# Scattering tokens in blocks of 112 indices instead of 107, with one start-up wait narrowed, logits ahead of the next turn, and a bank of its own for row numbers

## The chip, the cores and the metric

One core of a Trainium2 chip runs the whole kernel. The number that counts is the device time in microseconds (us). The engines are TensorE (PE in the profile; PEld is its weight load), VectorE (DVE), ScalarE (ACT), GpSimd (POOL) and SyncE (SP), which issues plain transfers; GpSimd issues the indirect ones, that write or read rows of a tensor in HBM by a list of row numbers.

## The reference

A tensor x of 4 x 1024 tokens with 128 features goes through three residual steps: a mixture of experts, causal attention, and the same mixture of experts again.

```python
def _L0_ffn_ref(x, expert_sel, keys, values):      # 64 experts, the best 4 for each token
    logits = xf @ expert_sel.T
    sel = jax.nn.sigmoid(logits)
    sel_val, sel_idx = jax.lax.top_k(sel, 4)
    gates = zeros.at[arange(N)[:, None], sel_idx].set(sel_val)
    h = jnp.einsum('nd,kde->nke', xf, keys)
    scores = jax.nn.relu(h) * gates[:, :, None]
    out = jnp.einsum('nke,kev->nv', scores, values)
x = x + 0.5 * _L0_ffn_ref(_layernorm(x), expert_sel, keys, values)
x = x + _L0_attn_ref(_layernorm(x), Wq, bq, Wk, bk, Wv, bv)
x = x + 0.5 * _L0_ffn_ref(_layernorm(x), expert_sel, keys, values)
```

## The kernel before

The 4096 tokens are 32 tiles of 128 (`NT`), in two halves of `HT` = 16; four tiles are a chunk (`CH`), so that a half has `RC` = 4 chunks. Each mixture of experts is routed by halves (four "routes", r = 0 to 3): normalise, transpose ("turn"), multiply with the selection matrix ("logits"), pick the four best experts of each token, sort copies of the tokens by expert into a tensor in HBM (`sorted_in`), run the experts over tiles of the sorted rows, and gather the results (`sorted_out`) back.

Routes 1 to 3 scatter each tile with four indirect transfers of 128 rows, one for each chosen expert (line 543, `scatter`). Route 0, that only this change touches, works otherwise. For each tile the copies of one expert are put into blocks of `XROWS` = 3 rows, so that one index moves 3 x 128 fp32 numbers, 1.5 KB. A tile needs at most `XB` = 213 blocks. They are split in two transfers of `XH` indices (line 529, `scatter_blocks`); `XN` = 2 `XH` is the number of blocks for which the work tiles have columns. Block numbers that no expert owns go to a dump behind the sorted rows. `SLOTS` and `NGR` follow from `XB`, not from `XH`.

The start of route 0 (all in `route_blocks` of each engine) does the four chunks of the first half: SP loads x by chunks, DVE computes statistics (`spread`), ACT two functions of them (`inverse_spread`), DVE `shifts`, ACT the normalised rows (`part_rows`), PE the turn, ACT a copy of it to `nT`, PE the logits, and DVE `take`, `pick` and `mark_twice` (`route_chunk`). DVE then counts blocks and prepares `x_row`, `x_shift` and others.

The loop over the 16 tiles follows. For tile t DVE makes `own(t)` (which expert owns which block column), PE `see(t)` (how many of a tile's tokens are up to each one, copied by ACT in `see_out`), PE `rank_blocks(t)` (a product of the two, and two small products for the row numbers, `x_pos_place`), DVE `hot(t)` (a comparison with `x_keys`, 128 x 3 `XN`, which gives three selection matrices, and an addition that gives the row numbers `x_pos`), PE `rows_of(t, a)` (three products that collect the rows of block half a in a PSUM bank), ACT `rows_out(t, a)` (a copy of them to `x_block`), and POOL the scatter. `x_block` is a ring of `X_RING` = 5 tiles: ACT's copy for tile t waits until the two scatters of tile t - 5 have landed (line 1117). Between the tiles the engines do the first steps of route 1: DVE a chunk of it at t = 5, 8, 11 and 14, statistics at 6 and 9 (those of its first two chunks are done in the start), shifts at 7 and 10; PE a turn at t = 2, 5, 8, 11 and logits at 3, 6, 9, 12; ACT the functions, the rows and the copy at t = 6, 9 / 1, 4, 7, 10 / 2, 5, 8, 11.

After the loop `route(1)` on PE and DVE computes the slots of the second half's tokens, and POOL starts `scatter(1)`. `experts(0)` runs on input tiles that SP loads when all block scatters have landed (`scatter_done(0)`, line 422); DVE copies the weights of the expert of each tile (line 1683), PE turns the tile (line 757) and multiplies (lines 770 and 781). `experts(1)` follows and needs `scatter(1)`.

SP's own queue holds, in program order: the loads of x for the first six chunks, 9 fills of 1 MB with zeros of the first half's `sorted_in` (the loads of the attention weights behind the second one), x for the last two chunks, keys and values of experts 0 to 31, 8 fills for the second half, keys and values of experts 32 to 63, and then the input tiles.

Semaphores order all of it by hand; every engine's program is a fixed list.

Of the kernel before, what the change touches and what calls it, by code (L numbers as in the profile page):

```python
# [20 lines left out]
def moe_attention_macaron_kernel(nc, x, Wq, bq, Wk, bk, Wv, bv, expert_sel, keys, values, out):  # L21
# [20 lines left out]
    XH = -(-XB // 2)  # L42
# [34 lines left out]
    with ctx:  # L77
# [119 lines left out]
        x_ahead = early(X1, P // 2).bitcast(bf16)  # L197
        mask_x = early(X1 + P // 2, E * HT).bitcast(bf16).rearrange("p (t a e) -> p t a e", a=2, e=E)
# [9 lines left out]
        ones_x = early(X2 + 16 * HT, P)  # L208
        later_e = early(X2 + 16 * HT + P, E)[0:E, :].bitcast(bf16)
# [36 lines left out]
        def x_pos_place(s):  # L246
            return bank67[0:XH, s % 2, XN:XN + 2]

# [9 lines left out]
        def logits_place(r, c):  # L258
            if r < HALVES:
                return bank23[:, c % 2, :]  # L260
            return (bank45, bank67)[c % 2][:, 1, :]
# [84 lines left out]
        x_rows_ready = sem("x_rows_ready")  # L346
        x_pos_mm = sem("x_pos_mm")
        x_hot_ready = sem("x_hot_ready")
# [40 lines left out]
        def _(sp):  # L389
# [10 lines left out]
            for c in range(RC + 2):  # L400
                load_x(c)
            sp.wait_ge(zero_ready, 1)
            rows = P * zero.shape[1] // D
            for h in range(HALVES):
# [6 lines left out]
                if h == 0:  # L411
                    for c in range(RC + 2, NT // CH):
                        load_x(c)
# [74 lines left out]
        def _(gp):  # L488
            me = SelfSync(gp, pool_self)
            me.did(nc.gpsimd.memset(ident[:, :], 0.0))  # L490
# [19 lines left out]
            nc.gpsimd.memset(eps_c[:, :], EPS).then_inc(const_ready, 1)  # L510
# [78 lines left out]
        def _(pe):  # L589
# [68 lines left out]
            def route_blocks():  # L658
                pe.wait_ge(const_ready, 19)
                for c in range(RC + 1):  # L660
                    if c < RC:
                        route_turn(0, c)
# [3 lines left out]
                    if c >= 1:  # L666
                        route_logits(0, c - 1)
# [12 lines left out]
                rank_blocks(1)  # L680
                for t in range(HT):
# [4 lines left out]
                    if t + 2 < HT:  # L686
                        rank_blocks(t + 2)
                    if t == HT - 3:
# [6 lines left out]
                    if t % 3 == 0 and 1 <= t // 3 <= RC:  # L695
                        route_logits(1, t // 3 - 1)
# [9 lines left out]
            def rank_blocks(t):  # L706
                pe.wait_ge(x_seen_ready, t + 1)
                pe.wait_ge(x_own_ready, t + 1)
                if t >= 2:
                    pe.wait_ge(x_hot_ready, t - 1)  # L710
                    pe.wait_ge(x_pos_ready, t - 1)
                nc.tensor.matmul(x_rank_place(t), x_seen[t % 3], x_own[t % 2], start=True, stop=True)
                if t == 0:
                    pe.wait_ge(x_rows_ready, 1)
                for a in range(2):
# [261 lines left out]
        def _(act):  # L977
            nc.scalar.preload_act_table_set("natural_log_exp_and_others")
            act.dma_start(w_in[0:E, 3, :], expert_sel).then_inc(sel_loaded, 16)
            act.wait_ge(const_ready, 19)  # L980
# [88 lines left out]
            def route_blocks():  # L1069
                for c in range(RC + 2):  # L1070
                    if c < RC:
                        inverse_spread(c, c % 2)
                    if 1 <= c <= RC:
                        act.wait_ge(shift_ready, c)
                        part_rows(c - 1, (c - 1) % 2, (c - 1) * CH, range(CH // 2))
                    if c == 1:
                        part_rows(0, 0, 0, range(CH // 2, CH)).then_inc(normed, 1)
                        sel_out()
                    if c >= 2:
                        copy_turned(c - 2, c % 2, turned_place(0, c - 2))  # L1080
                    if 2 <= c <= RC:
                        part_rows(c - 1, (c - 1) % 2, (c - 1) * CH, range(CH // 2, CH)).then_inc(normed, 1)
                for c in range(2):
                    inverse_spread(ROUTE_BASE[1] + c, c % 2)
# [3 lines left out]
                for t in range(HT):  # L1088
# [5 lines left out]
                    if c < RC:  # L1094
                        if part == 0 and c >= 2:
# [9 lines left out]
            def see_out(t):  # L1105
# [3 lines left out]
                if t >= 3:  # L1109
                    act.wait_ge(x_pos_mm, t - 2)  # L1110
# [137 lines left out]
        def _(dve):  # L1248
# [145 lines left out]
            def route_blocks():  # L1394
# [6 lines left out]
                for s in range(RC + 4):  # L1401
# [5 lines left out]
                    if s == 2:  # L1407
                        dve.wait_ge(const_ready, 19)
# [18 lines left out]
                    if s >= 4:  # L1427
                        c = s - 4
                        route_chunk(0, c).then_inc(x_marked, 1)
                        if c < 2:  # L1430
                            dve.wait_ge(x_in[RC + c], 16)
# [462 lines left out]
```

## Time and profile before

| | us |
|---|---|
| median of 3 runs (lowest, highest) | 723.6 (719.52, 727.38) |
| the profiled execution, its own time | 725.86 |
| its span in the profile | 724.0 |

| engine | busy us | share of the span |
|---|---|---|
| PE | 567.7 | 78% |
| PEld | 509.8 | 70% |
| POOL | 469.5 | 65% |
| DVE | 401.9 | 56% |
| ACT | 363.9 | 50% |

How to read the rows below: a row of the timeline has the start in us, the length in us, the engine, the line of the kernel, the operation, what is written and read, and in square brackets how long the engine idled before it and what ended that. SPq is the queue of transfers that SP issues. A timeline row can stand for several equal instructions (x6), and its length is then that of all. A row of the chain of waits has start, length and what it was; "DMA" in it is the time in which a transfer was on its way. A single line's view gives for its instructions the least, the median and the greatest duration in ns, and for its transfers the time from issue to landing.

### The profile page before, as it was taken

The page shows a single profiled execution, that of the slowest core. Times are in us where ns is not written, and L with a number is a line of the kernel's source. Part 1 is how long each engine was busy: PE and PEld are TensorE (multiplying, and loading weights), DVE is VectorE, ACT ScalarE, POOL GpSimd, SP SyncE. Part 2 cuts the span into 40 slices and gives each one's busy share as a digit, 9 for nine tenths or more (in the row PEclk, how much of TensorE's full clock was granted, in tenths as well). Part 3 has the DMA queues.
Part 4 walks back from the last instruction along what each step waited for, and adds up shares of the span by engine and source line. Part 5 has one row for each costly group of instructions (what it writes and reads, how often), then busy time and mean ns, then how long its engine had stood idle before and what let it go on. Part 6 is the DMA issues. An engine that isn't in the chain of part 4 may idle for free.

```text
span 724.0 us, 15662 instructions
## 1 busy us (share of the span) xinstructions
PE 567.7 (78%) x4216; PEld 509.8 (70%) x4217; DVE 401.9 (56%) x1840; ACT 363.9 (50%) x746; POOL 469.5 (65%) x462
## 2 busy tenths in 40 slices
PE   2590566329999899976879557985899999999977
PEld 2490565229989899964567435764699898998877
DVE  6862159333359245454576894557645725565482
ACT  5250223107767677657455255555475556766600
POOL 3064478877774177777776757776377772777772
PEclk9995568559999999998999779998799999999989
DMA  8999964678989688852221101111587656999795
GB/s 320 386 322 365 207 130 62 65 163 249 287 253 273 211 270 288 265 183 67 54 53 48 48 30 51 52 55 50 169 284 245 216 180 210 259 280 296 199 329 182
DMA packets 112696, 138.61 MB, mean 191 GB/s; under 512 B 29376, under 2 KB 72960, under 8 KB 110464
## 3 DMA queue, kind: packets, MB, share of 16 engines
q1 hardware_dynamic: 79472, 98.85, 42.7%
q0 software_dynamic: 32512, 38.00, 21.1%
q10 hardware_dynamic: 656, 1.08, 0.4%
q8 instruction: 27, 0.44, 0.3%
q14 instruction: 29, 0.24, 0.1%
HBM read 65.31 MB, written 72.37 MB: 190 GB/s over the span
## 4 chain that ended last, share of the span: by engine, by line
PE 50%; POOL 13%; DMA 12%; DVE 11%; issue 9%; ACT 4%; DVEq 0%; ACTq 0%; POOLq 0%
PE bank L770 13%; PE bank L781 12%; POOL yg L560 10%; DMA sorted_in<-yg,work 9%; PE bank L757 6%; PE bank L856 4%; POOL sorted_in L529 4%; PE bank L908 3%; PE bank L931 3%; DVE res L1658 2%; PE bank L921 2%; DVE stats L1270 1%; PE bank L725 1%; DVE left L1294 1%; PE bank L622 1%
## 5 line engine op out<-in xcount | busy, mean ns | idle before, releaser
L560 POOL DMA_INDIRECT yg<-sorted_out,pos x192 | 184.8, 962 | 95.1 <-issue 95.1
L543 POOL DMA_INDIRECT sorted_in<-xln,pos x192 | 188.7, 983 | 77.8 <-issue 57.3
L1683 DVE COPY wk<-keys_sb 128x128 f32 x528 | 91.8, 251 | 115.9 <-PE bank L770 94.5
L770 PE MATMUL bank<-sxT,wk 128*128 128x128 f32 x1056 | 142.6, 279 | 6.4 <-ACT sxT L1127 5.6
L781 PE MATMUL bank<-vals_sb,hT 128*128 x1056 | 140.8, 277 | 0.0
L770 PEld LDWEIGHTS bank<-sxT,wk 128*128 128x128 f32 x1056 | 130.3, 194 | 8.9 <-ACT sxT L1127 7.1
L781 PEld LDWEIGHTS bank<-vals_sb,hT 128*128 128x128 f32 x1056 | 129.4, 193 | 0.6
L529 POOL DMA_INDIRECT sorted_in<-yg,work x32 | 75.2, 2351 | 63.0 <-issue 41.1
L1141 ACT COPY yout<-bank 128x512 f32<-128x512 f32 x132 | 77.4, 586 | 54.2 <-PE bank L781 32.6
L1127 ACT COPY sxT<-bank 128x512 f32<-128x512 f32 x132 | 77.8, 590 | 41.6 <-PE bank L757 40.7
L1133 ACT ACTIVATE hT<-bank 128x512 f32<-128x512 f32 x132 | 79.2, 600 | 35.3 <-PE bank L770 34.2
L757 PE MATMUL bank<-ident,xin 128*128 128x128 f32 x528 | 82.3, 281 | 18.4 <-DMA xin<-sorted_in 17.0
L1658 DVE SCALAR_TENSOR_TENSOR res<-yg,gate,res (+1 forms) x192 | 53.3, 348 | 48.3 <-DMA yg<-sorted_out,pos 48.3
L757 PEld LDWEIGHTS bank<-ident,xin 128*128 128x128 f32 x528 | 63.4, 145 | 22.4 <-issue 20.0
L725 PE MATMUL bank<-xln,work 128*107 128x128 f32 x192 | 35.6, 348 | 38.3 <-ACT yg L1118 38.3
L725 PEld LDWEIGHTS bank<-xln,work 128*107 128x107 f32 x192 | 31.4, 231 | 39.7 <-issue 39.3
L1118 ACT COPY yg<-bank 107x384 f32<-107x384 f32 x32 | 15.0, 478 | 70.4 <-DMA sorted_in<-yg,work 61.7
L610 PE MATMUL bank<-ident,xln 128*128 128x128 f32 x96 | 20.2, 348 | 36.0 <-ACT xln L1001 22.6
L610 PEld LDWEIGHTS bank<-ident,xln 128*128 128x128 f32 x96 | 13.6, 176 | 38.9 <-ACT xln L1001 25.6
L908 PE MATMUL bank<-work 128*128 128x512 f32 (+3 forms) x96 | 37.6, 504 | 3.4 <-DVE xin L1750 1.8
L931 PE MATMUL bank<-xin,work 128*128 128x128 f32 x288 | 37.2, 275 | 0.0
L1211 ACT COPY work<-bank 128x128 f32<-128x128 f32 (+7 forms) x32 | 20.4, 636 | 31.0 <-PE bank L921 31.0
(225 smaller groups left out, 791.5 us busy)
## 6 DMA issues: line engine op xcount, KB each, us to landing
xin<-sorted_in SPq DMA_DIRECT2D x132, 256.0 KB
sorted_out<-yout SPq DMA_DIRECT2D x128, 256.0 KB
sorted_in<-work SPq DMA_DIRECT2D x17, 1024.0 KB, 12.6
sorted_in<-xln,pos POOLq DMA_INDIRECT x192, 2.2
yg<-sorted_out,pos POOLq DMA_INDIRECT x192
res<-in_L_attn_x_dram SPq DMA_DIRECT2D x8, 256.0 KB, 6.0
out_dram<-res SPq DMA_DIRECT2D x8, 256.0 KB, 4.0
sorted_out<-yout ACTq DMA_DIRECT2D x4, 256.0 KB
```

Of the source, the lines that this page charges most:

```text
L529: nc.gpsimd.indirect_dma_start(out=Xs[0], out_offset=bass.IndirectOffsetOnAxis(ap=x_pos[0:XH, t, a:a + 1], axis=0), in_=x_block[0:XH, t % ...
L543: nc.gpsimd.indirect_dma_start(out=Xs[h], out_offset=bass.IndirectOffsetOnAxis(ap=pos[:, t, k:k + 1], axis=0), in_=xln[:, t, :], in_offset ...
L560: nc.gpsimd.indirect_dma_start(out=yg[:, m % YR, k, :], out_offset=None, in_=Ys[h], in_offset=bass.IndirectOffsetOnAxis(ap=pos[:, h * HT + ...
L725: last = nc.tensor.matmul(bank45[0:XH, a, j * D:(j + 1) * D], x_hot[t % 2][:, j, a * XH:(a + 1) * XH], xln[:, t, :], start=True, stop=True)
L757: last = nc.tensor.transpose(bank01[:, s, q * P:(q + 1) * P], xin[:, u, q, :], ident[:, :])
L770: last = nc.tensor.matmul(bank23[:, s, q * P:(q + 1) * P], wk[:, u, q, :], sxT[:, s, q * P:(q + 1) * P], start=True, stop=True)
L781: last = nc.tensor.matmul(bank45[:, s, q * D:(q + 1) * D], hT[:, s, q * P:(q + 1) * P], vals_sb[:, bass.ds(e, 1), :].rearrange("p o d -> p ...
L1127: nc.scalar.copy(sxT[:, u % 2, :], bank01[:, u % 2, :]).then_inc(sxT_ready, 1)
L1133: nc.scalar.activation(hT[:, (u + 1) % 2, :], bank23[:, (u + 1) % 2, :], ACT.Relu).then_inc(h_ready, 1)
L1141: nc.scalar.copy(yout[:, u % 2, :, :].rearrange("p q d -> p (q d)"), bank45[:, u % 2, :]).then_inc(y_ready, 1)
L1658: ins = nc.vector.scalar_tensor_tensor(tile_of(res, at), row, gate[:, bass.ds(at, 1), k:k + 1].rearrange("p o d -> p (o d)"), tile_of(res, ...
L1683: last = nc.vector.tensor_copy(wk[:, s, q, :], keys_sb[:, bass.ds(e, 1), :].rearrange("p o d -> p (o d)"))
```

## The change

`XH` becomes the half of `XB` rounded up to a multiple of 16: 112 instead of 107, and `XN` 224 instead of 214. The work tiles move to make place.

The constant that ACT's first function needs, `eps_c`, is set first on POOL and has a semaphore of its own, `eps_ready`; ACT no longer waits for all 19 constants (PE and DVE wait for the 18 others). In the start PE does the logits of a chunk ahead of the turn of the next one, and ACT's order of steps follows that. The statistics and shifts of route 1's first two chunks leave the start and go to t = 0, 3 and 1, 4 of the loop, and the loads of x for these chunks go behind the first nine fills. The small products for row numbers get their own place in the second bank of `bank23`, all 16 tiles side by side, and a function of their own, `place_blocks_of`; `rank_blocks` signals `x_rank_mm` when the rank product alone is done, and that is what `hot` and `see_out` wait for. DVE's addition becomes `position(t)`, in iteration t, behind `hot(t + 1)`. As the logits of both halves would meet the row numbers in that bank, route 1's logits all use its first bank, with a wait for the read of the chunk before.

```diff
@@ -39,7 +39,7 @@
     XROWS = 3
     XB = (P * TOP + E * (XROWS - 1)) // XROWS
-    XH = -(-XB // 2)
+    XH = -(-XB // (2 * 16)) * 16
     XN = 2 * XH
...
@@ -244,7 +244,7 @@
 
         def x_pos_place(s):
-            return bank67[0:XH, s % 2, XN:XN + 2]
+            return bank23[0:XH, 1, 2 * s:2 * s + 2]
 
@@ -257,7 +257,7 @@
         def logits_place(r, c):
             if r < HALVES:
-                return bank23[:, c % 2, :]
+                return bank23[:, 0 if r else c % 2, :]
             return (bank45, bank67)[c % 2][:, 1, :]
...
@@ -397,7 +399,7 @@
                 sp.dma_start(bv_r[:, :], bv.rearrange("(o d) -> o d", o=1).to_broadcast([P, D])).then_inc(w_loaded, 16)
 
-            for c in range(RC + 2):
+            for c in range(RC):
                 load_x(c)
@@ -409,7 +411,7 @@
                         load_weights()
                 if h == 0:
-                    for c in range(RC + 2, NT // CH):
+                    for c in range(RC, NT // CH):
                         load_x(c)
@@ -487,6 +489,7 @@
         def _(gp):
             me = SelfSync(gp, pool_self)
+            nc.gpsimd.memset(eps_c[:, :], EPS).then_inc(eps_ready, 1)
             me.did(nc.gpsimd.memset(ident[:, :], 0.0))
...
@@ -656,15 +658,13 @@
 
             def route_blocks():
-                pe.wait_ge(const_ready, 19)
-                for c in range(RC + 1):
-                    if c < RC:
-                        route_turn(0, c)
+                pe.wait_ge(const_ready, 18)
+                for c in range(RC):
+                    route_turn(0, c)
                     if c == 0:
                         turn_sel()
                         pe.wait_ge(sel_ready, 1)
-                    if c >= 1:
-                        route_logits(0, c - 1)
+                    route_logits(0, c)
 
@@ -678,6 +678,7 @@
                 see(2)
                 rank_blocks(1)
+                place_blocks_of(0)
                 for t in range(HT):
@@ -685,6 +686,8 @@
                     if t + 2 < HT:
                         rank_blocks(t + 2)
+                    if t + 1 < HT:
+                        place_blocks_of(t + 1)
                     if t == HT - 3:
@@ -693,6 +696,7 @@
                         route_turn(1, t // 3)
                     if t % 3 == 0 and 1 <= t // 3 <= RC:
+                        pe.wait_ge(logits_out, RC + t // 3 - 1)
                         route_logits(1, t // 3 - 1)
@@ -708,10 +712,13 @@
                 if t >= 2:
                     pe.wait_ge(x_hot_ready, t - 1)
-                    pe.wait_ge(x_pos_ready, t - 1)
-                nc.tensor.matmul(x_rank_place(t), x_seen[t % 3], x_own[t % 2], start=True, stop=True)
+                nc.tensor.matmul(x_rank_place(t), x_seen[t % 3], x_own[t % 2], start=True, stop=True).then_inc(x_rank_mm, 1)
+
+            def place_blocks_of(t):
                 if t == 0:
                     pe.wait_ge(x_rows_ready, 1)
+                else:
+                    pe.wait_ge(x_pos_ready, t)
                 for a in range(2):
@@ -977,7 +984,7 @@
             nc.scalar.preload_act_table_set("natural_log_exp_and_others")
             act.dma_start(w_in[0:E, 3, :], expert_sel).then_inc(sel_loaded, 16)
-            act.wait_ge(const_ready, 19)
+            act.wait_ge(eps_ready, 1)
 
@@ -1067,21 +1074,26 @@
 
             def route_blocks():
-                for c in range(RC + 2):
-                    if c < RC:
-                        inverse_spread(c, c % 2)
-                    if 1 <= c <= RC:
-                        act.wait_ge(shift_ready, c)
-                        part_rows(c - 1, (c - 1) % 2, (c - 1) * CH, range(CH // 2))
+                def rows(c, part):
+                    act.wait_ge(shift_ready, c + 1)
+                    return part_rows(c, c % 2, c * CH, part)
+
+                for c in range(RC):
+                    inverse_spread(c, c % 2)
                     if c == 1:
-                        part_rows(0, 0, 0, range(CH // 2, CH)).then_inc(normed, 1)
+                        rows(0, range(CH)).then_inc(normed, 1)
                         sel_out()
-                    if c >= 2:
-                        copy_turned(c - 2, c % 2, turned_place(0, c - 2))
-                    if 2 <= c <= RC:
-                        part_rows(c - 1, (c - 1) % 2, (c - 1) * CH, range(CH // 2, CH)).then_inc(normed, 1)
-                for c in range(2):
-                    inverse_spread(ROUTE_BASE[1] + c, c % 2)
+                        copy_turned(0, 0, turned_place(0, 0))
+                    elif c == 2:
+                        rows(1, range(CH)).then_inc(normed, 1)
+                    elif c == 3:
+                        rows(2, range(CH // 2))
+                        copy_turned(1, 1, turned_place(0, 1))
+                        rows(2, range(CH // 2, CH)).then_inc(normed, 1)
+                rows(RC - 1, range(CH // 2))
+                copy_turned(RC - 2, RC % 2, turned_place(0, RC - 2))
+                rows(RC - 1, range(CH // 2, CH)).then_inc(normed, 1)
+                copy_turned(RC - 1, (RC - 1) % 2, turned_place(0, RC - 1))
                 see_out(0)
@@ -1092,7 +1104,7 @@
                     c, part = t // 3, t % 3
                     if c < RC:
-                        if part == 0 and c >= 2:
+                        if part == 0:
                             inverse_spread(ROUTE_BASE[1] + c, c % 2)
@@ -1107,7 +1119,7 @@
                     act.wait_ge(x_shifts_ready, 1)
                 if t >= 3:
-                    act.wait_ge(x_pos_mm, t - 2)
+                    act.wait_ge(x_rank_mm, t - 2)
                 nc.scalar.activation(x_seen[t % 3], x_seen_place, ACT.Identity, bias=x_shift[:, t:t + 1],
@@ -1405,7 +1417,7 @@
                         shifts(ROUTE_BASE[0] + s - 1, (s - 1) % 2)
                     if s == 2:
-                        dve.wait_ge(const_ready, 19)
+                        dve.wait_ge(const_ready, 18)
                         nc.vector.memset(lg[:, :, E:E + TOP], NONE)
@@ -1427,9 +1439,6 @@
                         c = s - 4
                         route_chunk(0, c).then_inc(x_marked, 1)
-                        if c < 2:
-                            dve.wait_ge(x_in[RC + c], 16)
-                            spread(ROUTE_BASE[1] + c, c % 2, HT + c * CH)
 
@@ -1448,9 +1457,6 @@
                 dve.wait_ge(x_numbered, 1)
                 me.did(nc.vector.tensor_tensor(x_first, x_cum, x_num[:, 0:HT], ALU.subtract))
-                for c in range(2):
-                    shifts(ROUTE_BASE[1] + c, c)
-
                 me.wait()
@@ -1472,6 +1478,7 @@
                     if t + 1 < HT:
                         hot(t + 1)
+                    position(t)
                     if t == 0:
@@ -1479,11 +1486,11 @@
                         dve.wait_ge(x_owner_mm, 1)
                         nc.vector.tensor_scalar(owner[0:1, 0, :], x_owner_place, float(E - 1), None, ALU.min).then_inc(owner_ready, 1)
-                    if t in (6, 9):
+                    if t in (0, 3, 6, 9):
                         c = t // 3
                         dve.wait_ge(x_in[RC + c], 16)
                         spread(ROUTE_BASE[1] + c, c % 2, HT + c * CH)
-                    if t in (7, 10):
+                    if t in (1, 4, 7, 10):
                         shifts(ROUTE_BASE[1] + t // 3, t // 3 % 2)
@@ -1497,11 +1504,14 @@
 
             def hot(t):
-                dve.wait_ge(x_pos_mm, t + 1)
+                dve.wait_ge(x_rank_mm, t + 1)
                 if t >= 2:
...
                 nc.vector.tensor_tensor(x_hot[t % 2], x_rank_place(t).unsqueeze(1).to_broadcast([P, XROWS, XN]), x_keys,
                                         ALU.is_equal).then_inc(x_hot_ready, 1)
+
+            def position(t):
+                dve.wait_ge(x_pos_mm, t + 1)
                 nc.vector.tensor_tensor(x_pos[0:XH, t, :], x_pos_place(t), x_dump_p[0:XH, t, :], ALU.add).then_inc(x_pos_ready, 1)
```

## Rows read from the trace of the kernel before

**Rows 1.** Page, costliest groups: what, count | busy us, mean ns | idle before, releaser

```profile
L1118 ACT COPY yg<-bank 107x384 f32<-107x384 f32 x32 | 15.0, 478 | 70.4 <-DMA sorted_in<-yg,work 61.7
```

**Rows 2.** Chain of waits of the first 170 us: start us, us, what

```profile
58.86 39.63 DMA sorted_in<-yg,work
...
99.04 13.88 DMA sorted_in<-yg,work
...
142.43 12.61 DMA sorted_in<-yg,work
```

**Rows 3.** Line 529, the block scatters: duration, and issue to landing

```profile
L529 POOL DMA_INDIRECT sorted_in<-yg,work x32: 2277/2281/4284, 40.6 to 142.4; - x32
...
DMA to landing us min/median/max: 8.8/17.4/39.6
```

**Rows 4.** Line 572, the gathers near the end, same view

```profile
L572 POOL DMA_INDIRECT vals_sb<-sorted_out,restart x16: 940/946/948, 687.5 to 706.6; - x16
...
DMA to landing us min/median/max: 4.1/6.1/7.3
```

**Rows 5.** Line 543, the ordinary scatters, same view

```profile
DMA to landing us min/median/max: 2.2/2.2/3.4
```

**Rows 6.** Stretches: start:end, length, PE, PEld, DVE, ACT, POOL busy, PE clock, DMA share, GB/s

```profile
40.00:100.00 60.00, 26.99 (x192) 26.07 (x192) 24.61 (x78) 16.53 (x42) 35.39 (x16) 0.73 1.02 285
102.00:124.00 22.00, 15.51 (x106) 14.97 (x105) 14.95 (x44) 8.22 (x21) 19.56 (x9) 0.81 0.49 54
```

**Rows 7.** Timeline of PE and DVE in the loop

```profile
40.91 0.89 PE L725 MATMUL bank<-xln,work 128*107 128x128 f32 x6
...
50.78 0.88 PE L725 MATMUL bank<-xln,work 128*107 128x128 f32 x6
...
51.77 0.41 DVE L1279 TENSOR_SCALAR lg<-bank 128x256 f32<-128x256 f32 x1
...
55.98 0.32 DVE L1497 TENSOR_SCALAR work<-work 128x214 f32<-128x214 f32 x1
...
57.02 0.86 DVE L1270 BATCH_NORM_STATS2 stats<-res 128x6 f32<-128x128 f32 x4
...
58.66 0.33 DVE L1497 TENSOR_SCALAR work<-work 128x214 f32<-128x214 f32 x1
```

**Rows 8.** Timeline of the start

```profile
17.55 0.42 DVE L1279 TENSOR_SCALAR lg<-bank 128x256 f32<-128x256 f32 x1 [2.25 <-PE bank L622]
...
30.67 0.43 DVE L1303 TENSOR_SCALAR work<-left 128x512 bf16<-128x512 f32 x1
...
35.99 0.83 DVE L1503 TENSOR_TENSOR work<-bank,work 128x642 f32<-128x642 f32 x1 [0.97 <-PE bank L716]
...
37.31 0.95 PE L725 MATMUL bank<-xln,work 128*107 128x128 f32 x3
```

**Rows 9.** Page, GB/s in 40 equal slices of the span

```profile
GB/s 320 386 322 365 207 130 62 65 163 249 287 253 273 211 270 288 265 183 67 54 53 48 48 30 51 52 55 50 169 284 245 216 180 210 259 280 296 199 329 182
```

**Rows 10.** Line 1300, DVE's mark: duration

```profile
L1300 DVE TENSOR_SCALAR mask<-left x12: 380/416/1677, 54.4 to 504.9; 128x256 bf16<-128x256 f32 x12
```

**Rows 11.** Timeline from the last mark to the first experts' products

```profile
124.82 2.27 DVE L1347 TENSOR_TENSOR_SCAN runs<-restart,mask 128x1024 bf16<-128x1024 bf16 x1
...
135.74 0.15 DVE L1352 TENSOR_SCALAR cnt_i<-bank 64x1 int32<-64x1 f32 x1 [8.65 <-PE bank L635]
...
145.95 0.98 POOL L543 DMA_INDIRECT sorted_in<-xln,pos  x1 [1.24 <-DVE pos L1322]
...
150.53 1.17 DVE L1683 COPY wk<-keys_sb 128x128 f32 x8 [2.61 <-issue]
...
159.97 2.04 PE L770 MATMUL bank<-sxT,wk 128*128 128x128 f32 x8
```

**Rows 12.** Timeline of POOL, the last scatter of the second half

```profile
226.86 0.96 POOL L543 DMA_INDIRECT sorted_in<-xln,pos  x1 [0.30 <-issue]
```

**Rows 13.** Busy time in stretches, the experts of the first half

```profile
163.00:240.00 77.00, 77.00 (x673) 74.80 (x672) 40.76 (x237) 55.43 (x100) 49.57 (x51) 1.00 0.83 256
```

More of the change, by code:

```diff
@@ L196, in moe_attention_macaron_kernel @@
         X1 = X0 + (XROWS + 1) * XN
-        x_ahead = early(X1, P // 2).bitcast(bf16)
-        mask_x = early(X1 + P // 2, E * HT).bitcast(bf16).rearrange("p (t a e) -> p t a e", a=2, e=E)
+        mask_x = early(X1, E * HT).bitcast(bf16).rearrange("p (t a e) -> p t a e", a=2, e=E)
         X2 = 4 * S + 4 * D
@@ L208, in moe_attention_macaron_kernel @@
         ones_x = early(X2 + 16 * HT, P)
+        x_ahead = early(X2 + 16 * HT + P + E, P // 2).bitcast(bf16)
         later_e = early(X2 + 16 * HT + P, E)[0:E, :].bitcast(bf16)
@@ L346, in moe_attention_macaron_kernel @@
         x_rows_ready = sem("x_rows_ready")
+        x_rank_mm = sem("x_rank_mm")
         x_pos_mm = sem("x_pos_mm")
+        eps_ready = sem("eps_ready")
         x_hot_ready = sem("x_hot_ready")
@@ L509, in _ @@
             nc.gpsimd.memset(tile_rows[:, :], float(P)).then_inc(const_ready, 1)
-            nc.gpsimd.memset(eps_c[:, :], EPS).then_inc(const_ready, 1)
             nc.gpsimd.memset(two_c[:, :], 2.0).then_inc(const_ready, 1)
```

## The prediction

> **What bounds the kernel now.** I read the page first: its costliest groups, then the chain of waits, then single lines. The group of ScalarE's copies of finished blocks stands out: 15 us of work, and ahead of it 70.4 us of idling that is put down to the scatter of those blocks [rows 1]. The chain says when: a transfer released it after 39.6 us and again after 13.9 us, and the last one took 12.6 us to land, at 155.04 [rows 2]. So the first 160 us, a fifth of the span, are held by 32 scatters of 107 rows of 1.5 KB.
>
> Then the lines themselves. One such scatter occupies POOL for 2281 ns and lands after 17.4 us in the median, 39.6 at worst [rows 3]; ScalarE's wait is for a place in their ring of five tiles. The gather near the end moves 128 rows of 3.5 KB, 2.8 times the bytes, with 946 ns on POOL and 6.1 us to landing [rows 4]; the ordinary scatters, 128 rows of 512 B, land in 2.2 us [rows 5]. Neither the number of rows nor the bytes explain 2281 ns and 17.4 us; what is left is the count itself. The stretches of time agree: from 102 to 124 the block scatters are alone in the queues, and the DMA engines are busy at 0.49 while moving 54 GB/s; from 40 to 100, where they share them with the bulk transfers, it is 1.02 and 285 GB/s [rows 6]. Per unit of busy share that is 110 against 279 GB/s. I take it that a 107-row transfer isn't divided over the engines as a 128-row one is (few engines carry its rows one after the other, and POOL writes more for it), and that 112 rows, seven for each of 16, is.
>
> Where nothing stalls, the stage runs far faster than POOL's 2.28 + 0.30 us per half tile: from tile 1 (40.91) to tile 5 (50.78) PE needs 9.87 us for four tiles, one turn and one logits among them [rows 7]. So PE and DVE are the next bound, not POOL.
>
> **The change, part by part.** *112 indices.* Bytes rise by 4.7%, the comparison of 642 columns to 672, the rank matmul from 214 to 224 columns: on DVE's 0.83 us [rows 8] some 0.04, over 16 tiles 0.6 us; I take 1 us for all of it. POOL's time for one: nearest row 0.95 us, as its number of rows is also divisible by 16 [rows 4]; the other end is 2.39 us (2.28 x 112/107), none below 0.85. With 0.95 and 0.30 between, 32 cost 40 us instead of 83. Landing: between the 2.2 us for 64 KB and the 6.1 us for 448 KB [rows 4, 5]; for 168 KB some 3.3 us, and up to twice that while bulk transfers take turns with it. The ring gives about 12 us before a copy has to wait, so nearly all of the 70.4 us goes.
>
> *ACT waits for one constant.* Its first instruction needs DVE's variance anyway, which is the work that covers POOL's constants. Nothing; if the cover were gone, a fraction of a microsecond.
>
> *Logits ahead of the next turn; two spreads out of the start, two shifts with them.* DVE's first reading of logits starts at 17.55 and its last mark ends at 31.10 [rows 8]. Between its chunks stood two spreads of 1.64 us each (57.02 to 58.66 is one) [rows 7]; without them 3.3 us go, and the earlier logits are needed for DVE to use that. Bounds 1 and 5 us; 3.3 taken. What is moved: DVE does both spreads in tiles 0 and 3, ACT their two activations each there. At those places DVE has 2.5 us a tile and 1.04 of work (55.98 to 57.02), so 1.64 fits.
>
> *Loads of x 4 and 5 behind nine fills.* SP's queue has then some 11 MB ahead of x 4, and the page's first slices move 320 to 386 GB/s [rows 9]: landed 29 to 35 us in. DVE asks for it in tile 0, behind its comparison for tile 1, at about 36. Nothing taken, 0 to 3 us for the range; the comparisons of tile 2 stand behind that wait.
>
> *Own bank for row numbers, own semaphore for ranks.* DVE's first comparison waited 0.97 us for the place matmuls [rows 8]; 0.6 of it goes. Against it stands a new order: the place matmuls of tile t+1 now wait for DVE's addition of tile t, so a late DVE holds PE for both. Also the addition for tile 15 now stands behind the last chunk of the second half, so its two scatters are issued some 3 us later relative to the copies. PE's new wait ahead of the second half's logits is for a read by DVE one chunk earlier, long done.
>
> **The sum for the stage.** First rows matmul: 37.31 - 3.3 - 0.6, with wider operations, about 34. Tiles 0 to 13: 14 x 2.47 = 34.6, and 1.1 because the first took 3.60 (37.31 to 40.91) [rows 7, 8]. Each chunk of the second half took DVE 4.2 us (51.77 to 55.98) [rows 7], but its mark takes 0.42 in the median and 1.68 where it runs beside POOL's 2.28 us instruction [rows 10]; with a short one about 3.0. A tile with a chunk is then 4.0 for DVE against 2.47: 1.6 over, and by the new order up to 3; I take 2, three times, 6 us. The last chunk ends at 34 + 35.7 + 6 + 4 = 80, and 2 for DVE's remaining stalls: 82.
>
> A rule bears on those stalls. Several plain DVE operations show two lengths, as the mark does [rows 10]. The Trainium skill, "SBUF — State Buffer", section "Who interferes with whom", says that VectorE in its two-port modes and GpSimd take one port pair in turn, and that the second is blocked for the whole instruction. By it shorter POOL instructions shorten DVE's worst stall, and the trace agrees (1.68 - 0.42 us is less than 2.28); by it alone the same total occupation would be spread over half the time, and my 2 us of stalls would be 6, for 674.
>
> After the last chunk: before, the scan began at 124.82, and DVE's first weight copy at 150.53, with 8.65 us of waiting for PE between, which was waiting for copies [rows 11]. Without these it is 17.1 us. So the first weight copy at 82 + 0.6 + 17.1 = 99.7 and experts' first products at about 101. The other path: bulk transfers. Up to 100, 17.1 MB were moved in 60 us [rows 6]; the 16 scatters that came later add 2.8 MB. 20 MB at 348 GB/s (mean of the page's first four slices [rows 9]) end at 97.5, at 285 GB/s at 110. The first input tiles queue behind them: 100 taken, and 3 us for their flight and for transposing them, which took 4.9 us when nothing was queued (155.04 to 159.97 [rows 2, 11]): 103. The later path counts: 159.97 - 103 = 57 us.
>
> What is late next: the scatter of the second half. It began at 145.95, 12.5 us of DVE's own work behind the scan [rows 11], so now at about 95; 64 scatters took 80.9 us to the last [rows 12], so they land at about 179. Experts of the first half run 77 of 77 us on PE [rows 13], from 103 to 183, and SP asks for the second half some 7 us ahead of their end: 2 us lost. Later stages move as a block. 57 - 2 = 55 us. The profiled execution's 725.9 gives 671; the median stands 2.3 us below it, which gives 669, and 1 us for wider operations: **670**.
>
> **Rivals.** *Likely (0.70): as worked out*, own range 658 to 682.
>
> *Loads bind longer (0.10).* Scatters now take engine time early and vals' second half is last in the queue. At the 285 GB/s of rows 6 the bulk ends at 110 and products start at 113: gain 47 - 1, so 678. For it: a busy share of 1.02 all that time. Against: the part of that share that moved little should go.
>
> *The pace holds, not the landing (0.12).* If 112 rows land quickly but POOL still takes 2.28 us, 32 x 2.58 = 83 us run from 37 to 120, landed 124, products at 129: gain 31, 692. PE at half clock would do the same: tiles of 3.6 us instead of 2.47 add some 17 us to the loop, gain 38, 687. For it: the granted clock falls wherever PE idles. Against: 946 ns with even more bytes.
>
> *Slower (0.05): 112 isn't divided either.* Place: each of 32 scatters, on POOL and on its one path. It decides if the count needs a power of two, say; 128 is the only good count in the trace. POOL + 32 x 0.11 = 3.4 us, landings + 4.7% of the 70.4 us waited = 3.3, the later numbers of tile 15 + 3, less 3 at the start which the ring's wait swallows: 731.
>
> *No change (0.03).* The Trainium skill, "DMA: Bandwidth & Descriptors", section on why a DMA counts by 16, has the general rule that the outer size's divisors up to 16 set the engines, 1 for 107 and 16 for 112; but also an exception, measured for direct copies issued by GpSimd: the rows rounded up per engine, so 107 would already be on all 16. By the rule the gain is the 670 above; by the exception nothing but the start is won, and that is swallowed: 722. As mechanism of this kernel: transfers that are slow for being many, against the 2.2 us of rows 5 in the same queue; the 2281 ns of rows 3 speak for the rule.
>
> **Numbers.** 670; of 0.90 for the first two and part of the third the range is 658 to 693, which takes in POOL's upper bound and the half clock and leaves out the slower and unchanged cases. A measurement of this kernel tells about 1% from no change. Faster by over 1%: 0.92; within 1%: 0.03; slower: 0.05.
>
> **What would show it.** Right: the scatters of blocks at about 0.95 us on POOL, landing at 3 to 6 us; ScalarE's copies waiting for matmuls and not for transfers; last block scatter issued at about 84; the first product at 101 to 106, and all after it as long as before. Wrong: POOL's line still above 2 us; landings above 12; products held until 110 or more by input tiles; a gap at the change from first to second experts above 3 us, that would give back the gain; a granted clock near 0.5 through the loop.

## The result, and the profile after

The changed kernel takes 669.78 us (median of four runs, 665.46 to 670.07) against 724.87 us for the kernel before in the same comparison: a ratio of 0.9235, with a 95% interval of 0.9169 to 0.9301. The forecast was 670, in a range of 658 to 693. The profiled execution took 669.53 us with a span of 667.8, 56.2 us less than the 724.0 before.

The block scatters have line 531 now. This is that line's view; it answers to [rows 3]:

```profile
L531 POOL DMA_INDIRECT sorted_in<-yg,work x32: 937/942/2092, 36.6 to 82.3; - x32
...
  ACT yg L1130: 4.2, 1
...
DMA to landing us min/median/max: 5.9/9.0/17.9
```

POOL's instruction fell from 2281 to 942 ns, the median landing from 17.4 to 9.0 us, and ScalarE waited once for the ring, 4.2 us, where the transfers had accounted for 61.7 us of its 70.4 us [rows 1]. The first lies at 36.6 and the last at 82.3, against 40.6 and 142.4.

What follows in the timeline answers to [rows 7, 8, 11 to 13]: first the loop, with DVE's mark in it, then the stretch up to the experts' first products, then the second half's last scatter and its first input tile.

```profile
33.52 1.60 PE L732 MATMUL bank<-xln,work 128*112 128x128 f32 x6
...
36.97 0.89 PE L732 MATMUL bank<-xln,work 128*112 128x128 f32 x6
...
47.00 0.89 PE L732 MATMUL bank<-xln,work 128*112 128x128 f32 x6
...
50.76 0.39 DVE L1312 TENSOR_SCALAR mask<-left 128x256 bf16<-128x256 f32 x1
...
55.77 0.89 PE L732 MATMUL bank<-xln,work 128*112 128x128 f32 x6
...
76.47 2.27 DVE L1359 TENSOR_TENSOR_SCAN runs<-restart,mask 128x1024 bf16<-128x1024 bf16 x1
...
81.06 0.15 DVE L1364 TENSOR_SCALAR cnt_i<-bank 64x1 int32<-64x1 f32 x1 [2.32 <-PE bank L637]
...
88.68 0.98 POOL L545 DMA_INDIRECT sorted_in<-xln,pos  x1 [5.45 <-DVE pos L1334]
...
91.54 1.29 DVE L1693 COPY wk<-keys_sb 128x128 f32 x8 [0.87 <-issue]
...
103.87 1.97 PE L764 MATMUL bank<-ident,xin 128*128 128x128 f32 x8 [17.85 <-DMA xin<-sorted_in]
...
105.63 2.08 PE L777 MATMUL bank<-sxT,wk 128*128 128x128 f32 x8
...
169.54 0.95 POOL L545 DMA_INDIRECT sorted_in<-xln,pos  x1 [0.30 <-issue]
...
190.53 0.63 PE L764 MATMUL bank<-ident,xin 128*128 128x128 f32 x4 [1.32 <-issue]
```

The experts' first product moved from 159.97 to 105.63, by 54.3 us. That is the whole gain of the span but for 2 us. DVE has its first weights at 91.54, and PE then waits for input tiles to 103.87. The chain of waits says with what the new stretch is filled:

```profile
38.45 9.46 SPq L409
...
58.50 33.61 SPq L418
92.11 0.05 issue
92.30 11.43 DMA xin<-sorted_in
103.73 0.14 issue
103.87 1.97 PE bank L764 x8
```

L409 is SP's fills and L418 its load of values: SP was held for 33.6 us while issuing the latter, and the first input tile took 11.4 us behind it. So the stage's bound has passed from the block scatters to SP's bulk transfers. Two stretches of the same profile (columns as in [rows 6]) show the DMA engines busy throughout, at five times the 54 GB/s that the block scatters moved alone:

```profile
80.00:90.00 10.00, 4.27 (x12) 1.46 (x12) 6.11 (x31) 1.50 (x6) 2.90 (x4) 0.53 0.96 306
90.00:100.00 10.00, 0.00 (x0) 0.00 (x0) 3.12 (x20) 0.00 (x0) 7.70 (x8) 0.50 0.92 282
```

### The profile page after: what moved, and what is told of

Read it like the earlier page. It is cut to its first block, busy times and chain, and to the rows that moved or that the text cites. A ratio compares the mean times of both kernels' runs of the same rounds, so it can differ in the third digit from the quotient of the medians.

```text
span 667.8 us, 15648 instructions
## 1 busy us (share of the span) xinstructions
PE 556.5 (83%) x4216; PEld 498.5 (75%) x4217; DVE 387.3 (58%) x1840; ACT 365.6 (55%) x746; POOL 422.8 (63%) x462
## 2 busy tenths in 40 slices
DMA packets 95799, 138.63 MB, mean 208 GB/s; under 512 B 12096, under 2 KB 56192, under 8 KB 93568
## 4 chain that ended last, share of the span: by engine, by line
PE 51%; SPq 13%; POOL 11%; issue 8%; DVE 7%; DMA 5%; ACT 3%; DVEq 0%; ACTq 0%; POOLq 0%
PE bank L777 14%; PE bank L788 13%; POOL yg L562 11%; PE bank L764 7%; SPq L418 6%; PE bank L863 4%; SPq L409 4%; PE bank L915 3%; PE bank L938 3%; DMA sorted_out<-yout 2%; DVE res L1668 2%; SPq L393 2%; DMA xin<-sorted_in 2%; PE bank L928 2%; ACT xln L1008 1%
## 5 line engine op out<-in xcount | busy, mean ns | idle before, releaser
L1693 DVE COPY wk<-keys_sb 128x128 f32 x528 | 90.3, 249 | 118.1 <-PE bank L777 95.6
L531 POOL DMA_INDIRECT sorted_in<-yg,work x32 | 31.8, 993 | 44.9 <-ACT yg L1130 38.3
L938 PEld LDWEIGHTS bank<-xin,work 128*128 128x128 f32 x288 | 34.5, 192 | 0.0
L1008 ACT ACTIVATE xln<-res,shift,rstd 128x128 f32<-128x128 f32 x76 | 31.3, 485 | 3.9 <-DVE shift L1286 3.8
L1798 DVE TENSOR_REDUCE nmax<-bank 128x1 f32<-128x128 f32 (+7 forms) x32 | 24.1, 754 | 11.5 <-PE bank L918 11.5
```

What stands on the lines that cost most here:

```text
L938: last = nc.tensor.matmul(bank23[:, j % 2, 0:D], PT[:, j % 2, n * P:(n + 1) * P], V[:, row, n, :], start=(n == 0), stop=(n == i))
L1693: last = nc.vector.tensor_copy(wk[:, s, q, :], keys_sb[:, bass.ds(e, 1), :].rearrange("p o d -> p (o d)"))
```

## The experiments

**The count alone.** The kernel before with the new count, and only the tile that was in the way moved.

```diff
-    XH = -(-XB // 2)
+    XH = -(-XB // (2 * 16)) * 16
-        x_ahead = early(X1, P // 2).bitcast(bf16)
-        mask_x = early(X1 + P // 2, E * HT)...
+        mask_x = early(X1, E * HT)...
+        x_ahead = early(X2 + 16 * HT + P + E, P // 2).bitcast(bf16)
```

> The kernel before with 112 indices alone (x_ahead moved to make place). Theory: the count is all of the gain, since the start's savings end in the wait for the bulk loads, which now set the first input tile (in the changed kernel it came 12 us behind the first weight copies). Then 668 to 672 us, POOL's instruction 0.94 us, first turn of input tiles at 103 to 105. Rival 1: the start's 3.9 us count, 673 to 676. Rival 2: the reordered start and the separate bank carry a good part of the gain: 690 or more.

Measured: 669.64 us, ratio 0.9255 (0.9171 to 0.9339). The 56 us are the count's, to within what the intervals can tell. The expectation was wrong about the way there, though. The first turn of input tiles came at 100.0, not at 103 to 105, and the chain of waits has the landing of the last block scatter ahead of it, not SP's load:

```profile
86.67 5.71 DMA sorted_in<-yg,work
...
92.39 7.43 DMA xin<-sorted_in
...
99.96 1.99 PE bank L757 x8
```

SP was through with its last load of values at 87.6 here and at 92.1 in the changed kernel. So with the count alone the experts' first product came at 101.7, 3.9 us earlier than in the changed kernel, and that is lost again later: from the first gather to the end of the span it takes 475.2 us, against 472.3. The other parts of the change thus don't shorten this stage once the count is 112. One thing that differs in SP's queue is the place of two loads of x, which the changed kernel has behind the fills; that this is what delays SP wasn't tested.

**All but the count.** The changed kernel with the old count.

```diff
-    XH = -(-XB // (2 * 16)) * 16
+    XH = 107
```

> The changed kernel with 107 indices, all else kept. Theory: POOL 2.28 us and landings of 17 us return, and with them the time: 718 to 726 us, since the ring's wait swallows what the start saves. Rival: the other parts are worth something by themselves, 700 to 715.

Measured: 720.71 us, ratio 0.9942 (0.9908 to 0.9977). The line of its block scatters:

```profile
L531 POOL DMA_INDIRECT sorted_in<-yg,work x32: 2277/2281/2489, 37.0 to 138.3; - x32
...
DMA to landing us min/median/max: 8.8/16.5/41.0
```

The 2281 ns are back to the digit, so neither the start's order nor the new bank has a part in them. The ring's wait does not swallow all of the start's saving: some 4 us stay, and the last scatter is issued at 138.3 instead of 142.4. With 112 the saving stays in DVE's path and not in the time: its first weights are at 91.54 in the changed kernel and at 96.6 in the kernel with the count alone, and both take 670 us.

**Other counts.** The changed kernel with a count of 108, and with one of 111.

```diff
-    XH = -(-XB // (2 * 16)) * 16
+    XH = 108        # and XH = 111 in the second kernel
```

> The changed kernel with 108 indices: 12 divides it, 16 does not. By divisors: 9 rows on each of 12 engines, POOL just under 1.0 us, landing near that of 112, 668 to 674 us. If only multiples of 16 count: POOL 2.28 us, landings of 17 us, some 722. If rows were rounded up over all engines, 107 would have been as good as 108, and the 2.28 us would stay too.

> The changed kernel with 111 indices: its largest divisor up to 16 is 3. By divisors: 37 rows on each of 3 engines. Between 7 rows for 0.94 us and 107 rows for 2.28 us, in a line, POOL takes 1.34 us; landing 9 to 15 us; the ring of five tiles gives some 12 us, so some waits: 668 to 690 us. If only multiples of 16 count: like 107, 722, with POOL at 2.3 us.

Measured, one run each: 675.2 and 685.3 us, the first 1 us above the range expected for it, the second within its range. The lines of the scatters, 108 first:

```profile
L531 POOL DMA_INDIRECT sorted_in<-yg,work x32: 982/986/3221, 36.6 to 86.7; - x32
...
DMA to landing us min/median/max: 5.2/10.4/22.6
```

```profile
L531 POOL DMA_INDIRECT sorted_in<-yg,work x32: 1344/1349/3418, 36.8 to 106.3; - x32
...
  ACT yg L1130: 31.6, 8
...
DMA to landing us min/median/max: 5.5/11.3/29.4
```

One row more than 107 brings 2281 to 986 ns, and 111 rows cost more than 108, at 1349 ns. Size can't do that. Each count's largest divisor up to 16 can: 1, 12, 3 and 16 engines for 107, 108, 111 and 112, with 107, 9, 37 and 7 rows on each. POOL's times in the order of rows on an engine (7, 9, 37, 107) are 942, 986, 1349 and 2281 ns; the line through the ends has 13.4 ns for each row and gives 969 and 1344 for the two between. It is the rule of the Trainium skill, "DMA: Bandwidth & Descriptors", section on why a DMA increments its semaphore by 16, and the trace agrees with it. The exception it tells for some direct copies, rows rounded up per engine, would have made 107 and 108 alike. They took 2281 and 986 ns, so it does not hold for these indirect transfers.

The lines of packets in the profiles (107, 111, 108 and 112, each of its own kernel) bear on it too:

```profile
DMA packets 112695, 138.59 MB, mean 192 GB/s; under 512 B 29376, under 2 KB 72960, under 8 KB 110464
```

```profile
DMA packets 100919, 138.64 MB, mean 203 GB/s; under 512 B 17504, under 2 KB 61184, under 8 KB 98688
```

```profile
DMA packets 95799, 138.44 MB, mean 206 GB/s; under 512 B 12480, under 2 KB 56064, under 8 KB 93568
```

```profile
DMA packets 95799, 138.63 MB, mean 208 GB/s; under 512 B 12096, under 2 KB 56192, under 8 KB 93568
```

With 107 there are 29376 - 12096 = 17280 more packets under 512 bytes than with 112, 540 for each of 32 scatters, or 36 for each of 15 engines: one for every three rows of 107. It fits engines that carry none of the rows being given placeholders for them. The other counts fit to the packet. With 111 it is (17504 - 12096) / 32 = 169, which is 13 for each of 13 engines, and 37 rows make 13 groups of up to three. With 108 it is (12480 - 12096) / 32 = 12, which is 3 for each of 4 engines, and 9 rows make 3 groups. The packets from 512 B to 2 KB, the second number less the first, are 43584 with 107 and with 108, 43680 with 111 and 44096 with 112. That is none, none, 3 and 16 more for each scatter: one single row left over on each of 3 and of 16 engines, as 37 and 7 leave one over when they go by threes, while 9 leaves none and 107 leaves two. The number of engines is still inferred and not read off, but both classes of packets and POOL's time agree with 1, 12, 3 and 16. It is also where the busy share of 0.49 at 54 GB/s [rows 6] can come from, and why POOL's time follows the rows on one engine and not the total. That the small packets are placeholders, and that they cost this, is a reading: no run shows what is in them.

**What bounds the stage now.** The changed kernel again, with no edit, and beside it the same with four more fills of 1 MB into a tensor of their own, ahead of the second half's.

> The changed kernel beside the three that follow, to compare them on one chip: 667 to 672 us.

```diff
                 if h == 1:
+                    for k in range(4):
+                        sp.dma_start(spill[k * rows:(k + 1) * rows, :]..., zero[:, :]).then_inc(filled[h], 16)
```

> The changed kernel with 4 more fills of 1 MB (to a tensor that nobody reads) ahead of the second half's fills in SP's queue. If the bulk transfers set the first input tile, the 4.2 MB at some 400 GB/s show in full: 10 us more, first turn at 114, about 680. Rival: DVE's path (weight copies at 91.5 us) or PE sets it: 0 to 2 us more.

The waits for `filled` count the four new fills too, so the second half's scatter waits for them.

Measured: 670.01 us (0.9236, 0.9194 to 0.9279) and 680.17 us (0.9369, 0.9318 to 0.942). 10.2 us for 4.2 MB, which is 412 GB/s. The turn of the first input tiles:

```profile
114.94 1.94 PE L769 MATMUL bank<-ident,xin 128*128 128x128 f32 x8 [29.24 <-DMA xin<-sorted_in]
```

DVE had its weights at 92.8, about as before, so the rival with DVE's path falls. The second half's scatter began at 99.0 instead of 88.7, and was still done long before the second experts' first tile at 202.9. So in the changed kernel SP's bulk transfers hold the input tiles, by their whole length. The kernel without an edit had its first product at 107.8, against 105.63 in the first profile of the same kernel: differences of 2 us at this place are within what one kernel shows.

**Loads moved out of the way.** Keys and values of experts 32 to 63 behind the first six input tiles in SP's queue, and then only the values.

```diff
-                es = slice(h * E // 2, (h + 1) * E // 2)
-                sp.dma_start(keys_sb[:, es, :], keys[es]...).then_inc(keys_loaded[h], 16)
-                sp.dma_start(vals_sb[:, es, :], values[es]...).then_inc(vals_loaded[h], 16)
+                if h == 0:
+                    load_experts(0)        # the same two loads
...
                 for g in range(UN, UN + 2):
                     load(g, n0 + g, g % UN)
+                if r == 0:
+                    load_experts(1)
```

The second kernel has this in their place:

```diff
+                load_keys(h)
+                if h == 0:
+                    load_values(0)
...
                 for g in range(UN, UN + 2):
                     load(g, n0 + g, g % UN)
+                if r == 0:
+                    load_values(1)
```

> The changed kernel with keys and values of experts 32 to 63 loaded behind the first six input tiles instead of ahead of them. If the bulk transfers set the first input tile: first turn at 93 to 96 in place of 103.9, then a stall before the fifth group of tiles (it waits for these values) until about 110; gain 4 to 8 us, 662 to 666. Rival 1: SP is held while it issues these loads (33.6 us before), so that stores and input tiles come late: no gain or a loss. Rival 2: the bulk does not set the start: no change.

> As the kernel before this one, but the keys stay ahead and only the values (2.1 MB) come behind the first six input tiles: first turn at 97 to 99, less to wait for before the fifth group, gain 4 to 6 us: 664 to 666. Rival: SP held by the issue, no gain.

Measured: 672.88 (0.9258, 0.9219 to 0.9297) and 669.85 us (0.9226, 0.9182 to 0.9269): no gain from either, where 662 to 666 was expected. PE's timeline of the first of them:

```profile
92.43 1.94 PE L770 MATMUL bank<-ident,xin 128*128 128x128 f32 x8 [6.68 <-DMA xin<-sorted_in]
...
115.08 1.11 PE L770 MATMUL bank<-ident,xin 128*128 128x128 f32 x4 [9.19 <-DMA xin<-sorted_in]
...
116.97 2.07 PE L783 MATMUL bank<-sxT,wk 128*128 128x128 f32 x8 [0.78 <-ACT sxT L1145]
```

It starts 11.4 us earlier, as expected, and gives it back: the next input tiles stand behind the moved loads, for 9.2 us, and PE, having stood idle, then works for some 5 us at the lower of its two clocks (granted clock 0.50 from 115 to 120, which is 1.2 GHz; 2.07 us for eight matmuls in place of 1.06). SP's queue in the same kernel:

```profile
96.13 6.06 SPq L405 DMA_DIRECT2D vals_sb<-in_L_ffn_values_dram  x1
...
102.55 8.03 SPq L440 DMA_DIRECT2D xin<-sorted_in  x1
```

SP was held for 6.1 us by the values and then for 8.0 us by the next input tile. So the tile's place behind the moved loads and SP's being held, the first rival of that expectation, aren't told apart here.

**The same loads in another queue.** ACT issues them where it is idle, behind its copy of the attention weights, and in a second kernel ahead of it.

```diff
             route_blocks()
+            load_experts(act, 1)        # second kernel: here
             weights_out()
+            load_experts(act, 1)        # first kernel: here
             experts(0)
```

> The changed kernel with keys and values of experts 32 to 63 issued by ACT, in its own queue, when it has copied the attention weights (86 us), where it is idle until the first input tile. If the trouble of the two kernels with late loads was that input tiles stood behind them in SP's queue: first turn at 92 to 94, no wait for input tiles at the seventh group (9.2 us there), but PE waits ahead of the fifth group for the values until about 106: gain 6 to 9 us, 661 to 664. Rival 1: ACT is held by issuing them and copies late, first products at 100 or more: 0 to 3 us. Rival 2: the DMA engines' bandwidth is the bound whatever the order, and input tiles and stores are as late as before: 668 to 671.

> The same, issued ahead of the copy of the attention weights, at about 81 us: the loads can start 5 us earlier, while the fills are still running: 0 to 3 us better than the kernel before this one if PE waits for the values; if ACT is held, the copy of the weights is late and PE's rank products with it, and nothing is gained.

Measured: 671.05 (0.9252, 0.921 to 0.9294) and 670.87 us (0.9249, 0.9214 to 0.9285): nothing again, where the first was expected at 661 to 664. The first of them, DMA stretches and PE:

```profile
80.00:90.00 10.00, 3.90 (x11) 1.40 (x12) 5.72 (x29) 2.13 (x8) 3.88 (x5) 0.59 0.60 188
90.00:100.00 10.00, 1.09 (x4) 0.71 (x4) 3.49 (x22) 0.59 (x1) 7.56 (x9) 0.50 1.07 310
```

```profile
98.09 1.09 PE L768 MATMUL bank<-ident,xin 128*128 128x128 f32 x4 [11.65 <-DMA xin<-sorted_in]
103.14 1.11 PE L768 MATMUL bank<-ident,xin 128*128 128x128 f32 x4 [3.96 <-DMA xin<-sorted_in]
...
107.44 1.12 PE L768 MATMUL bank<-ident,xin 128*128 128x128 f32 x4 [1.48 <-DMA xin<-sorted_in]
```

From 80 to 90 the queues ran half empty (0.60 and 188 GB/s, against 0.96 and 306 in the changed kernel), and from 90 on they were full, with input tiles, the second half's scatters and the moved loads sharing them. The input tiles came one by one. In the second kernel the stretch from 80 to 90 was nearly full (0.91 and 294 GB/s), but ACT was held for 9.7 us by the values and copied the attention weights at 90.59 instead of 86.48.

That the bandwidth is the bound, and not the order, is the reading that fits the six kernels of this part best: more bytes cost their full length, and the same bytes elsewhere bring nothing. It does not fit without a rest. In the kernel with both loads late and in the first of these two the DMA engines stood idle for some 4 of the 10 us from 80 to 90 (busy share 0.57 and 0.60), and the time grew by 2.9 and 1.0 us, not by 4. The reading stays an inference, for a version with fewer bytes in front of the experts wasn't tried; the fills can't simply be dropped, since the experts read the rows that they clear.

## Why the prediction was right, and where its steps missed

**The cause: right.** The count was read off three lines: 2281 ns for 107 rows against 946 for 128 larger ones, 17.4 us to landing against 6.1, and 54 GB/s at a busy share of 0.49 [rows 3, 4, 6]. The count alone gives the whole gain, the rest without it 4 us, and the packets of four counts agree with the division over engines that was assumed.

**POOL's time: right**, 0.95 us forecast, 0.942 measured. **Landing: mis-sized.** The term was 3.3 us, up to twice that beside the bulk; it was 9.0 in the median and 17.9 at worst. What was taken from rows without bulk beside them was scaled too little. It cost one wait of 4.2 us, as the ring has 12 us. By the prediction's own signs the median lies between right (3 to 6 us) and wrong (above 12), and the worst beyond.

**The start: right**, first rows matmul at 34, measured 33.52.

**The loop: forecast too long.** Four tiles take 10.03 us (36.97 to 47.00), against 9.87 in [rows 7]; the moved spread among them was said to fit, though 1.04 + 1.64 = 2.68 is more than 2.47. Three tiles with a chunk, a spread, a turn and logits take 8.77 (47.00 to 55.77), 1.4 more than three times 2.47, where 2 were taken; DVE's stalls, for which 2 stood in the sum, did not occur. The last chunk took 2.7 us (73.60 to 76.27), where the sum had 4 for its tile, and ended at 76.3, not at 82. DVE's mark took 0.39 us (50.76) in place of 1.68, and 0.6 to 0.69 in two of the four with 111 rows. Beside each other, the mark and POOL's instruction, with 107 rows (the kernel before) and with 111:

```profile
93.81 2.28 POOL L529 DMA_INDIRECT sorted_in<-yg,work  x1 [0.30 <-issue]
94.51 1.68 DVE L1300 TENSOR_SCALAR mask<-left 128x256 bf16<-128x256 f32 x1
```

```profile
85.59 1.35 POOL L531 DMA_INDIRECT sorted_in<-yg,work  x1 [0.30 <-issue]
86.43 0.60 DVE L1312 TENSOR_SCALAR mask<-left 128x256 bf16<-128x256 f32 x1
```

Both marks start inside POOL's instruction and end 0.1 us after it (96.19 after 96.09, 87.03 after 86.94), so the mark is held to that end. It agrees with the rule that the prediction takes from the Trainium skill, "SBUF — State Buffer", section "Who interferes with whom". With 112 rows the four marks took 0.39 to 0.40 us, as none of them started inside such an instruction, but for its last 0.1 us. The 674 that the prediction drew from the rule rested on something else, that POOL's total occupation stays: its block scatters were busy for 75.2 us before and for 31.8 in the changed kernel.

**DVE's path after the loop: forecast too long.** 17.1 us from scan to first weights without the wait for PE; measured 91.54 - 76.47 - 2.32 = 12.75. In the sum I carried over the operations lengthened beside POOL. They are 2.6 us of the 4.3 (line 1364 took 1.53 us before and 0.27 now, lines 1316 and 1317 together 1.5 and 0.3); the other 1.7 is DVE's idling just ahead of the first weights, 2.61 us before [rows 11] and 0.87 now, for which I have no cause. Together with the loop, DVE's path ended 8 us earlier than forecast.

**The bulk: the step that set the number, and 2.6 us short.** The sum took the later of two paths, DVE's with 101 and the bulk's with 103; the first product came at 105.63. The rate was right, 344 GB/s from 40 to 103.7, where 348 was taken; by then 21.9 MB had passed and not 20, input tiles among them. Had DVE's path been the later one, its error of 8 us would have gone into the result. The rival with bulk transfers that bind longer had products at 113; the measured time lies between the two.

**The moved loads of x: put at nothing, with the wrong place in view.** DVE did not wait for them in tile 0, as forecast. What they may do to SP's queue stood in no term, and SP was done with its bulk loads at 92.1, 4.5 us later than with the count alone. The run with the count alone differs in the other parts too, so the cause is open.

**The second half's scatter: missed.** 2 us were to be lost at the change from first to second experts, from a start at 95 and a landing at 179. It began at 88.68, because DVE was early, and its last transfer was issued at 169.54, 21 us ahead of the first tile of the second experts. The first tile of the second experts moved from 245.36 to 190.53, by 54.8 us: nothing was lost there.

**What was won by other parts.** The forecast had them swallowed; with 112 they are, by the bulk transfers; with 107, where it named the ring's wait for it, 4.2 us stay (0.6%). The 722 forecast for a count that makes no difference can be held against the kernel with 107, at 720.71: right in size, but part of the saving is not swallowed.

**A rival's sum.** The terms of the slower case, 3.4, 3.3 and 3 us, give 733 from 723.6, or 730 with the start's 3 us taken off, not 731. No chance hangs on it.

So 54.3 us came where 57 - 2 had been forecast, two errors of 2.7 and 2 us cancelled, and 1.5 us more came later in the span. That the total came within 1 us of the forecast is in part luck. I can't give a cause for the 1.5 us: the time from the first gather to the end of the span was 473.9 us before, 472.3 in the changed kernel and 470 to 476 in the others.

## What to carry to other kernels

Look for a transfer whose issue takes longer than that of a larger one, and factor its outer size: 107 rows cost POOL 2.4 times as long as 112, and the stage 56 us. Padding to a multiple of 16 was cheap here, and even 108 brought 50 of the 56 us in its one run. Before adding up gains on a path, work out the second path to the same point as well: here the input tiles came 12 us after DVE's first weights, and four other arrangements of the loads, and the new start beside the count, brought nothing.

## What the runs showed of the hardware that I had not expected

- POOL's time for one of these indirect transfers follows the rows on one engine, as inferred from the divisor, by 13.4 ns for each, and not the total: 942 ns for 112 rows over 16, 2281 for 107 on one.
- A scatter of 107 rows comes with 540 more small packets than one of 112, as many as 15 engines without rows would need at one for three rows, and the busy share beside it was 0.49 for 54 GB/s.
- One DVE operation, the mark, was held until POOL's indirect transfer instruction ended: 1.68 us beside one of 2.28, 0.60 beside one of 1.35, 0.39 where it did not start inside one.
- Beside bulk transfers, a transfer over all engines still took 9 us to land, though the ordinary scatters of 64 KB, without them, took 2.2 in the median [rows 5].
- Moving 4.2 MB of loads behind or beside the first input tiles brought the first of them up to 11.4 us earlier and the next ones later (waits of 9.2 us, and of 11.7, 4.0 and 1.5 us), with no gain in time.
